# Expert blocks in three interleaved runs, with a run's weights fetched where its expert changes

### Which function is being tuned?

```python
logits = jnp.einsum('bsd,de->bse', x, gate_w) + gate_b
probs = jax.nn.softmax(logits, axis=-1)
top_probs, top_idx = jax.lax.top_k(probs, 2)
top_probs = top_probs / jnp.sum(top_probs, axis=-1, keepdims=True)
dispatch = jnp.sum(jax.nn.one_hot(top_idx, n_experts, dtype=x.dtype) * top_probs[..., None], axis=-2)
h1 = jnp.einsum('bsd,edh->bseh', x, w1)        # w1, w2: 16 x 256 x 512
h2 = jnp.einsum('bsd,edh->bseh', x, w2)
hidden = jax.nn.silu(h1) * h2
expert_out = jnp.einsum('bseh,eho->bseo', hidden, w3)   # w3: 16 x 512 x 256
return jnp.einsum('bseo,bse->bso', expert_out, dispatch)
```

### Which lines change?

Step `b` no longer works block `b` but block `in_run(turn, k)`: the 54 blocks are cut into three runs of 18 neighbours, and step `b` takes the next block of run `b % 3`. So each of the three sets of weight buffers sees the blocks of one run, in order. A set is fetched where the block's expert is another than that of the block before it in the run; elsewhere the transfers carry a false condition (`cond`). Both experts are read into registers behind the wait for the buffers, where one was read ahead of it. Rows are gathered and outputs stored by the new block number; the output rows of each block stay where they were.

```diff
--- before.py
+++ after.py
@@ -1417,6 +1417,13 @@
         for k in range(nb - unroll, nb):
             body(k, k % unroll)
 
+    run = nb // WB
+
+    def in_run(turn, k):
+
+
+        return turn * AB + (k % WB) * run + k // WB
+
     with ExitStack() as ctx:
         def sb(n, shape, dt=F32, bufs=AB):
             return [ctx.enter_context(nc.sbuf_tensor(f"moe_{n}{u}", shape, dt)) for u in range(bufs)]
@@ -1441,11 +1448,12 @@
             @block.gpsimd
             def _(pool):
                 def gather(b, k):
+                    q = in_run(b // unroll, k)
                     if b >= AB:
                         pool.wait_ge(turned, b - (AB - 1))
                     own_waits(pool, m)
                     pool.indirect_dma_start(rows[k % AB][:], None, m.node_table[:, :],
-                                            bass.IndirectOffsetOnAxis(ap=r.node_of_slot[:, b:b + 1], axis=0)).then_inc(rows_in[k % AB], 16)
+                                            bass.IndirectOffsetOnAxis(ap=r.node_of_slot[:, q:q + 1], axis=0)).then_inc(rows_in[k % AB], 16)
 
                 pool.wait_ge(m.norm_table_stored, 32)
                 for b in range(nb):
@@ -1454,27 +1462,40 @@
 
             @block.sync
             def _(sp):
-                def load(b, k):
-                    e = sp.value_load(r.block_expert[0:1, bass.DynSlice(b, 1)], min_val=0, max_val=EXPERTS - 1)
-                    one = bass.DynSlice(e, 1)
+                def expert_of(q):
+                    return sp.value_load(r.block_expert[0:1, bass.DynSlice(q, 1)], min_val=0, max_val=EXPERTS - 1)
+
+                def load(b, k, q):
+
                     u = k % WB
                     if begun(b, WB):
                         sp.wait_ge(y_up, b - (WB - 1))
+                    e = expert_of(q)
+                    other = e != expert_of(q - 1) if begun(b, WB) else None
+                    one = bass.DynSlice(e, 1)
                     for w, wd in ((w1[u], io["w1"]), (w2[u], io["w2"]), (w3[u], io["w3"])):
-                        sp.dma_start(w[:], wd[one, :, :].rearrange("a (k p) h -> p (a k) h", p=P)).then_inc(w_in[u], 16)
-
-                def store(b, k):
+                        sp.dma_start(w[:], wd[one, :, :].rearrange("a (k p) h -> p (a k) h", p=P), cond=other).then_inc(w_in[u], 16)
+
+                def store(b, k, q):
                     sp.wait_ge(y_ready, b + 1)
-                    sp.dma_start(m.routed[bass.DynSlice(b * P, P), :], out[k % AB][:]).then_inc(stored[k % AB], 16)
-
-                def load_and_store(b, k):
-                    load(b, k)
+                    sp.dma_start(m.routed[bass.DynSlice(q * P, P), :], out[k % AB][:]).then_inc(stored[k % AB], 16)
+
+                def load_and_store(turn, k):
+                    b, q = turn * unroll + k, in_run(turn, k)
+                    load(b, k, q)
                     if begun(b, WB):
-                        store(b - WB, (k - WB) % unroll)
-
-                blocks(sp, load_and_store)
+                        store(b - WB, (k - WB) % unroll, q - 1)
+
+                turns = nb // unroll
+                for k in range(unroll):
+                    load_and_store(0, k)
+                with sp.Fori(1, turns - 1) as turn:
+                    for k in range(unroll):
+                        load_and_store(turn, k)
+                for k in range(unroll):
+                    load_and_store(turns - 1, k)
                 for b in range(nb - WB, nb):
-                    store(b, b % unroll)
+                    store(b, b % unroll, in_run(b // unroll, b % unroll))
                 for k in range(PLACES):
                     sp.wait_ge(m.placed[k], EDGE_COLS // PLACES * 16)
                 sp.dma_start(s.out.both[:], m.slot_table[0:P * PAIR_BLOCKS, :].rearrange("(p b) v -> p b v", p=P)).then_inc(m.slots_landed, 16)
```

### Where does the old version spend its time?

The page is one execution under the profiler, slowest core; times in us unless marked ns, Lnnn a source line. Parts: engine busy times, 40 slices in busy tenths (PEclk is TensorE's granted clock), DMA queues, the critical chain, the costliest instruction groups (busy, mean ns, idle before and its releaser), DMA issues. The chain is left out here.

```text
span 2537.1 us, 42282 instructions
## 1 busy us (share of the span) xinstructions
PE 1946.8 (77%) x12455; PEld 1719.3 (68%) x12456; DVE 1416.1 (56%) x4152; ACT 1092.5 (43%) x2065; POOL 1630.0 (64%) x1434
## 2 busy tenths in 40 slices
PE   2989999999999999985636888881466666651968
PEld 2888888888888888875626877771354444441867
DVE  5566677677776666655561111114755555547973
ACT  1555656556655665652201111110266666651321
POOL 1677888888888888886557776655177777750000
PEclk9999999999999999997758999996678888775988
DMA  7776766666666666667107888873233333370001
GB/s 211 198 167 137 135 131 132 137 133 139 141 130 137 140 138 132 137 108 175 42 1 231 280 267 264 259 246 105 75 106 106 104 104 106 105 83 24 1 10 41
DMA packets 204390, 337.35 MB, mean 133 GB/s; under 512 B 38399, under 2 KB 125164, under 8 KB 203825
## 3 DMA queue, kind: packets, MB, share of 16 engines
q0 software_dynamic: 92320, 142.07, 28.4%
q1 hardware_dynamic: 111105, 193.05, 25.8%
q10 hardware_dynamic: 900, 1.50, 0.3%
HBM read 266.13 MB, written 70.37 MB: 133 GB/s over the span
## 5 line engine op out<-in xcount | busy, mean ns | idle before, releaser
L705 POOL DMA_INDIRECT edge_sums<-edge_agg,edge_slot x316 | 549.8, 1740 | 114.8 <-issue 89.0
L1815 POOL DMA_INDIRECT att_got<-head_table,att_idx x352 | 336.0, 954 | 155.5 <-issue 86.2
L691 POOL DMA_INDIRECT edge_nf<-node_table,edge_node_idx x316 | 326.9, 1035 | 152.3 <-issue 93.8
L1047 POOL DMA_INDIRECT slot_table<-by_src_pair,by_src_row_i x320 | 312.9, 978 | 131.9 <-issue 94.5
L499 PE MATMUL edge_e_ps<-edge_w_high,edge_hid_low 128*128 128x256 f32 x1264 | 367.5, 291 | 33.4 <-DVE edge_hid_low L899 16.7
L899 DVE TENSOR_TENSOR edge_hid_low<-edge_whole,edge_hid_high 128x512 fp32r<-128x512 f32 x316 | 216.9, 690 | 301.6 <-ACT edge_hid_high L839 301.3
L500 PE MATMUL edge_e_ps<-edge_w_low,edge_hid_high 128*128 128x256 f32 x1264 | 352.1, 279 | 0.0
L501 PE MATMUL edge_e_ps<-edge_w_high,edge_hid_high 128*128 128x256 f32 x1264 | 351.9, 278 | 0.0
L499 PEld LDWEIGHTS edge_e_ps<-edge_w_high,edge_hid_low 128*128 128x128 f32 x1264 | 239.7, 190 | 52.1 <-DVE edge_hid_low L899 31.2
L499 PE MATMUL edge_h_ps<-edge_eat_high,edge_w_low 128*128 128x512 f32 x632 | 252.5, 400 | 24.5 <-DVE edge_eat_low L895 23.7
L1503 PE MATMUL moe_h_ps<-moe_xt,moe_w 128*128 128x128 f32 x1728 | 216.8, 287 | 55.4 <-DMA moe_w<-in_L_ffn_w_dram 55.2
(11 more groups left out here) (338 smaller groups left out, 3763.6 us busy)
## 6 DMA issues: line engine op xcount, KB each, us to landing
moe_w<-in_L_ffn_w_dram SPq DMA_DIRECT2D x162, 512.0 KB
edge_ea<-in_edge_attr_dram SPq DMA_DIRECT2D x77, 448.0 KB
edge_dst_row<-dst_rows SPq DMA_DIRECT2D x79, 256.0 KB, 4.6
routed<-moe_out SPq DMA_DIRECT2D x54, 128.0 KB
att_got<-head_table,att_idx POOLq DMA_INDIRECT x352
edge_sums<-edge_zeros SPq DMA_DIRECT2D x8, 640.0 KB
slot_table<-by_src_pair,by_src_row_i POOLq DMA_INDIRECT x320
edge_nf<-node_table,edge_node_idx POOLq DMA_INDIRECT x316
```

The lines of the kernel that those rows point to most:

```text
L691: pool.indirect_dma_start(nf[u][:, j, :], None, m.node_table[:, :], bass.IndirectOffsetOnAxis(ap=node_idx[u][:, j:j + 1], axis=0)).then_in ...
L705: pool.indirect_dma_start(m.sums[k][:, :], bass.IndirectOffsetOnAxis(ap=slot[u][:, j:j + 1], axis=0), agg[u][:, j, :], None, compute_op=AL ...
L1047: pool.indirect_dma_start(m.slot_table[:, :], bass.IndirectOffsetOnAxis(ap=self.row_i[:, c:c + 1], axis=0), self.pair[:, c, :], None).then ...
L1815: pool.indirect_dma_start(got[v][:, j, :], None, m.head_table[:, :], bass.IndirectOffsetOnAxis(ap=idx[v][:, j:j + 1], axis=0)).then_inc(la ...
```

### How fast was the old version?

| | us |
|---|---|
| median of 3 runs | 2537.67 (2536.57 to 2541.24) |
| span of the profiled execution | 2537.1 |
| TensorE matmul busy | 1946.8 (77%) |
| TensorE weight load busy | 1719.3 (68%) |
| GpSimd busy | 1630.0 (64%) |
| VectorE busy | 1416.1 (56%) |
| ScalarE busy | 1092.5 (43%) |
| expert stage | about 1347 to 1726 of the span |

### Did it help?

Run time stayed within half a per cent, down by 0.48%.

The changed kernel took 2524.89 us in the median of 20 runs (2516.19 to 2535.01), the kernel before 2536.21 us (2527.5 to 2553.47, 20 runs). The ratio is 0.9952 with a 95% interval of 0.9939 to 0.9966, so the change saves 12 us, from 9 to 15. The profiled executions are 16.8 us apart (spans 2537.1 and 2520.3 us), and the expert stage holds nearly all of it.

A forecast was written before the change was run, and what follows sets the result against it. The prediction took GpSimd's pace near 6.3 us a block as the expert stage's floor. A ceiling of 33 us less 10 us of visible stalls gave 23 us net, so 2514 us, range 2501 to 2532.

The forecast's parts named there:

- GpSimd's floor: Expert stage: four edge scatters and one gather between two gathers hold GpSimd to about 6.3 us a block.
- TensorE waited for weights: Expert stage: TensorE stood 55.2 + 15.4 = 70.6 us waiting for weights, most of which would lose their cause.
- neighbouring blocks share an expert: Expert stage: neighbouring blocks mostly have one expert, so at most 15 fetches at changes follow the three cold ones.
- The ceiling of the gain: Expert stage: about 33 us at most, with GpSimd next in line and TensorE faster only over the last four blocks.
- the stalls left: Changes of expert: fifteen stalls of about 3 us, 45 us on TensorE, of which 10 us stay visible.
- 32 us of slack: TensorE under GpSimd's pace: 54 x 0.6 us that, with the gather buffers, hide part of the stalls.
- the two register reads delay a fetch: SyncE, between the wait and the fetch: two register loads estimated at 1 to 2 us.
- The way to the other side: SyncE's longer body takes over 7 us a block; about 2560 us at 7.4; slower by over 0.2% had chance 0.06.

### Why was the prediction right in its side and short in its size?

The forecast was 2514 us, 23 us less than before, in a range of 2501 to 2532. Measured were 2524.89 us, 12 us less by the ratio of 0.9952 (9 to 15), and 15.4 us less in the expert stage of the trace (from the first hidden product, x by `w1` and `w2`, to the last output product, by `w3`).

**The main cause of the outcome.** 37 of the 54 weight fetches are gone, and TensorE's waits for weights fell from 55.2 us in 38 waits to 35.3 us in 11; the stage went from 376.3 to 360.9 us. It did not go to GpSimd's floor of 341.2 us (measured with the fetches at changes left out), because each of the 14 fetches left at a change of expert now costs TensorE 4.4 us. With only two edge scatters a block, which takes GpSimd out of the way, the stage took 362.2 us, the same as the changed kernel's 360.9; with the fetches at changes left out as well, 300.3 us. So after the change TensorE with its stalls sets the end of the stage, and GpSimd doesn't. Taking the blocks in interleaved order may have a small price of its own. With all 54 blocks fetching in that order and the register reads ahead of the wait for the buffers, the stage took 385.5 us against 376.3 before, one trace each, and whether the order makes any of these 9 us is open.

**That TensorE waited for weights, and neighbouring blocks share an expert.** Right as a cause. At most 15 fetches at changes were forecast, and the bytes (337.35 to 279.15 MB) give 14. The amount was misread: the forecast added the 15.4 us of the weight load's rows to the 55.2 us of the matmul's, but 10 of those 12 waits are the same stalls, told twice. That TensorE would need 308 us without them came out near the measured 300.3 us by luck. What the double count put in stood for a loss the forecast didn't have, above all the 13.0 us that the hidden products took longer before the change (busy for 216.8 us against 203.8 without stalls), part of it at the lower clock: after a wait of 2.12 us 32 of them took 5.47 us instead of 3.8, at a granted clock of 0.68 of full over that stretch. The ceiling of the gain rested on GpSimd's rows and not on this figure.

**That GpSimd sets a floor near 6.3 us a block, for a gain of at most 33 us.** Right as a floor: without fetches at changes its gathers came every 6.36 us and the stage took 341.2 us, 35.1 us less than before. The traffic of the weights didn't change the price of a scatter on GpSimd: 961 ns with 54 fetches and with 17, 962 with three. The Trainium skill, page "Perfetto Trace Analysis", section "DMA Instruction — SWDGE (GPSIMD)", says that the recorded end of such an instruction is the end of writing its descriptors, not of moving the data; the traces fit that, with 961 ns where the core moved 268 GB/s and 962 where it moved 42.

**That the stalls left would cost 10 us beyond what the buffers hide.** This term of the sum failed: it was mis-sized. It measured 360.9 - 341.2 = 19.7 us. Fifteen stalls of 3 us, 45 us in all, were put against 32 us of slack; the runs show 61.9 us for 14 fetches (362.2 - 300.3), against 40.9 us of slack (341.2 - 300.3), which leaves 21. Two things make most of the 4.4 us of a fetch. Waiting is 42.8 / 14 = 3.1 us of it, about as forecast. The rest wasn't in the forecast: in one such wait of 3.53 us the granted clock went from 1.00 of full to 0.50, its lower level, and the next 32 products took 6.66 instead of 3.74 us. With the stalls the hidden products were busy for 220.8 us and without them for 203.8, so 17.0 / 14 = 1.2 us a fetch. The Trainium skill, page "TensorE: Matmul & The Clock Gate", section "HAM oscillation — how this bites in real kernels", describes a wait for a transfer that lets the clock fall so that the next work starts slow; the trace agrees, with 0.50 of the full clock and 6.66 us behind that wait.

**That the two register reads delay a fetch by 1 to 2 us.** Right: a fetch started 1.56 us after the output product it waits for, against 0.18 before. With the reads put ahead of the wait the kernel took 2510.61 us and the stage 350.3 us, 10.6 us shorter, so this delay alone makes about 10.6 of the 19.7 us.

**Why so few fetches cost so much.** Before, the 51 fetches after the first three cost (376.3 - 300.3) / 51 = 1.5 us each, as the stage stood well above GpSimd's 341.2 us. The change left a quarter of them, each at three times the price, and so 61.9 of TensorE's 76.0 us of loss stayed. Two things raise the price. One is that both registers are now read behind the wait for the buffers: with all 54 blocks fetching in the new order a fetch cost 1.7 us ((385.5 - 300.3) / 51) with the reads ahead of the wait and 3.1 us ((460.3 - 300.3) / 51) with them behind it. The other is that a fetch stands alone, which takes it from 3.1 to 4.4 us. While all blocks fetch, one stall gives time to the next fetch too (27 waits for 51 fetches, with the reads behind the wait); a single fetch pays the whole of its stall. The changed kernel itself shows the sharing: in the two places where a fetch came 5.5 to 5.7 us behind another, the second caused no wait. The forecast priced a change of expert by its lead and the reads, and so had most of the wait; the sharing explains why the mean wait before the change, 1.5 us, would have been too low a price.

**The way to the other side, SyncE needing over 7 us a block.** That SyncE's longer body would make the kernel slower didn't come true: three transfers with a false condition were issued in 0.42 us, three real ones in 1.40, and two output products without a stall between them stand 5.52 us apart.

### What carries over to other kernels?

A series of waits for transfers is no sum of independent prices. Before taking most of the transfers away, work out what a single one costs when it stands alone: its whole latency less its lead, with the time at the lower clock behind it, and not the mean wait of the series.

When a decision (a register read, a comparison) is needed ahead of a transfer, take it before the wait that the transfer needs anyway; here some 1.2 us of lead on 14 fetches was worth 10.6 us of the stage, beside the 15.4 us that the change itself gained there.

A second engine close behind the bottleneck is tested by relieving it alone and together with the bottleneck. Relieving it alone gave nothing here, relieving the bottleneck alone 19.7 us, and both together 61 us. And where two queues of one engine show the same wait, it is counted once.

### What did the runs show of the hardware?

- A real transfer of 512 KB takes SyncE about 0.4 us to issue (three mostly in 1.40 to 1.45 us); with a false condition it takes 73 to 84 ns (three in 0.42 us with what lies between). It still raises its semaphore: with nothing fetched after the cold fetches, TensorE's waits on the count of finished transfers were all met.
- Two register reads from on-chip memory, with a comparison, delay a transfer behind them by about 1.1 us (1.56 against 0.42 us from the end of the output product to the transfer; over 13 fetches 1.44 to 1.83 against 0.39 to 0.43).
- In these runs few long waits cost TensorE more clock than many short ones: with 11 waits for weights of 3.2 us in the kernel after, the hidden products were busy for 220.3 us, with 38 of 1.5 us before for 216.8, with none (two scatters a block, three fetches) for 203.8. With 27 waits of 4.0 us it was 249.7.
- 1.5 MB of weights were there 7.2 us after the issue when they came alone (1447.66 to 1454.82), and 8.4 us when every block fetched (1523.09 to 1531.49). Over the fetches that were waited for, the time from issue to the first product ranges from 6.9 to 8.3 us after and from 6.8 to 9.4 us before, with medians of 7.2 and 7.9.
